# A transformer block on one core: the attention stage's turns in another order, scores in two halves, weight transposes in another bank

### Which function is being tuned?

```python
h = layernorm(x) * (1 + ca) + sa
K, Q, V = h @ Wk, h @ Wq, h @ Wv
attn = softmax(where(causal, Q @ K.T / sqrt(128), -inf)) @ V
x = x + ga * attn
h = layernorm(x) * (1 + cb) + sb
scores = sigmoid(h @ gate_w.T) + gate_bias            # 64 experts in 8 groups
# the 4 best groups, then the 6 best experts in them; their weights divided by their sum: comb
y = shared_expert(h) + sum_e comb[:, e] * (silu(h @ eg_w[e].T) * (h @ eu_w[e].T)) @ ed_w[e].T
out = x + gb * y
```

### What was edited?

The turns of all four engines are written in another order, so that `first_rows` and `key_side` of chunk i+1 stand in turn i ahead of the second half of the scores of chunk i; `scores` is called once for each batch element. The maxima of chunk i are taken in turn i, the residual of chunk i-1 stands first in VectorE's turn, and the first norm's statistics are taken two chunks ahead. The transposes of the weights (`comb_rows`) go to bank 1, which `key_side` uses, and stand one turn later; the last two stay in bank 5.

```diff
--- before.py
+++ after.py
@@ -255,7 +255,7 @@
         xnT_ps = [bank[0], bank[5]]
         g_ps, v_ps = bank[1], bank[2]
         attn_ps = [bank[3], bank[4]]
-        combT_ps, logit_ps, o_ps = bank[5], bank[6], bank[7]
+        combT_ps, logit_ps, o_ps = [bank[1]] * (NC_ - 2) + [bank[5]] * 2, bank[6], bank[7]
 
         gate_ps = [bank[0], bank[2]]
         up_ps = [bank[1], bank[3]]
@@ -458,17 +458,19 @@
                                         ALU.mult).then_inc(comb_done, 1)
 
             deviation(0, 0)
+            deviation(0, 1)
+            gate_values(0)
             for i in range(NC_ + 2):
+                if i >= 2:
+                    split_rows(i - 2)
                 if i + 1 < NC_:
-                    deviation(0, i + 1)
+                    gate_values(i + 1)
+                if 1 <= i <= NC_:
+                    deviation(1, i - 1)
+                if i + 2 < NC_:
+                    deviation(0, i + 2)
                 if i >= 4:
                     combine(i - 4)
-                if 1 <= i <= NC_:
-                    deviation(1, i - 1)
-                if i < NC_:
-                    gate_values(i)
-                if i >= 2:
-                    split_rows(i - 2)
             combine(NC_ - 2)
             for c in range(NC_):
                 shared_hidden(c)
@@ -543,7 +545,7 @@
                 for q in range(BPC):
                     act_e.wait_ge(max_done, BPC * c + q + 1)
                     wait(act_e, pT_mm, BPC * (c - 1) + q + 1)
-                    wait(act_e, x2_done, c)
+                    wait(act_e, rsum_done, c)
                     for r, w in enumerate((slice(0, P), slice(P, SW))):
                         ins = nc.scalar.activation(probs[:, q, w], attn_ps[q][:, w], ACT.Exp,
                                                    bias=neg_max[:, 2 * q + r:2 * q + r + 1],
@@ -574,7 +576,7 @@
                 act_e.wait_ge(combT_mm, c + 1)
                 if c >= 2:
                     act_e.wait_ge(comb_out[c % 2], 16 * (c // 2 + 1 - c % 2))
-                nc.scalar.activation(combT[:, c % 2, :], combT_ps[0:E, :], ACT.Copy,
+                nc.scalar.activation(combT[:, c % 2, :], combT_ps[c][0:E, :], ACT.Copy,
                                      accum_out=comb_sum[:, c:c + 1]).then_inc(combT_done, 1)
 
             def silu_step(at, c):
@@ -623,23 +625,26 @@
 
             act_e.wait_ge(qk_mm, 1)
             nc.scalar.activation(wqk[:], bank[3][:, 0:D], ACT.Copy, scale=float(D) ** -0.5).then_inc(wqk_ready, 1)
-            for i in range(NC_ + 2):
-                if i < NC_:
-                    modulated_rows(i)
+            modulated_rows(0)
+            key_side(0)
+            for i in range(NC_ + 3):
                 if 1 <= i <= NC_:
                     probabilities(i - 1)
+                if i >= 3:
+                    router_tanh(i - 3)
+                if 1 <= i <= NC_:
                     values(i - 1)
                     transposed_probabilities(i - 1)
-                if i < NC_:
-                    key_side(i)
-                if i >= 2:
+                if 2 <= i < NC_ + 2:
                     normalised(i - 2)
-                if i >= 2:
+                if i + 1 < NC_:
+                    modulated_rows(i + 1)
+                if 2 <= i < NC_ + 2:
                     expert_rows(i - 2)
-                if i >= 2:
-                    router_tanh(i - 2)
-                if i >= 4:
-                    comb_rows(i - 4)
+                if i >= 5:
+                    comb_rows(i - 5)
+                if i + 1 < NC_:
+                    key_side(i + 1)
             for c in range(NC_):
                 if c in COMB_BEFORE:
                     comb_rows(COMB_BEFORE[c])
@@ -700,6 +705,7 @@
                     pe.wait_ge(mod_copied, 2)
                 pe.wait_ge(hT_done, c + 1)
                 wait(pe, gT_done, c)
+                wait(pe, combT_done, c - 5)
                 nc.tensor.matmul(g_ps[:], wqk[:], hT[c % 2][:], start=True, stop=True).then_inc(g_mm, 1)
 
             def values(c):
@@ -710,22 +716,21 @@
                                            wv_g[c % 2][:, t // 2, :], start=True, stop=True)
                 ins.then_inc(v_mm, 1)
 
-            def scores(c):
-                if c == 0:
+            def scores(c, q):
+                if c == 0 and q == 0:
                     keep_warm(WARM_GAP)
                 pe.wait_ge(gT_done, c + 1)
                 g, h = gT[c % 2], hT[c % 2]
-                for q in range(BPC):
-                    wait(pe, pT_done, BPC * (c - 1) + q + 1)
-                    r0 = slice(SEQ * q, SEQ * q + P)
-                    r1 = slice(SEQ * q + P, SEQ * (q + 1))
-                    s = attn_ps[q]
-                    nc.tensor.matmul(s[:, 0:P], g[:, r0], h[:, r0], start=True, stop=False)
-                    nc.tensor.matmul(s[:, 0:P], ident[:], causal[:], start=False, stop=True)
-                    nc.tensor.matmul(s[:, P:2 * P], g[:, r1], h[:, r0], start=True, stop=True)
-                    nc.tensor.matmul(s[:, 2 * P:SW], g[:, r1], h[:, r1], start=True, stop=False)
-                    nc.tensor.matmul(s[:, 2 * P:SW], ident[:], causal[:], start=False,
-                                     stop=True).then_inc(s_mm, 1)
+                wait(pe, pT_done, BPC * (c - 1) + q + 1)
+                r0 = slice(SEQ * q, SEQ * q + P)
+                r1 = slice(SEQ * q + P, SEQ * (q + 1))
+                s = attn_ps[q]
+                nc.tensor.matmul(s[:, 0:P], g[:, r0], h[:, r0], start=True, stop=False)
+                nc.tensor.matmul(s[:, 0:P], ident[:], causal[:], start=False, stop=True)
+                nc.tensor.matmul(s[:, P:2 * P], g[:, r1], h[:, r0], start=True, stop=True)
+                nc.tensor.matmul(s[:, 2 * P:SW], g[:, r1], h[:, r1], start=True, stop=False)
+                nc.tensor.matmul(s[:, 2 * P:SW], ident[:], causal[:], start=False,
+                                 stop=True).then_inc(s_mm, 1)
 
             def transposed_probabilities(c):
                 for q in range(BPC):
@@ -751,7 +756,6 @@
                 ins.then_inc(o_mm, 1)
 
             def second_rows(c):
-                wait(pe, combT_done, c - 2)
                 wait(pe, h2T_done, c)
                 transposes(1, c)
 
@@ -766,10 +770,13 @@
 
             def comb_rows(c):
                 pe.wait_ge(comb_done, c + 1)
-                pe.wait_ge(h2T_done, min(c + 3, NC_))
+                if c < NC_ - 2:
+                    pe.wait_ge(gT_done, min(c + 6, NC_))
+                else:
+                    pe.wait_ge(h2T_done, NC_)
                 wait(pe, combT_done, c)
                 for t in range(TPC):
-                    ins = nc.tensor.transpose(combT_ps[0:E, t * P:(t + 1) * P], comb[:, t, :], ident[:])
+                    ins = nc.tensor.transpose(combT_ps[c][0:E, t * P:(t + 1) * P], comb[:, t, :], ident[:])
                 ins.then_inc(combT_mm, 1)
 
 
@@ -820,30 +827,36 @@
                                               ident[:])
                 ins.then_inc(yT_mm, 1)
 
-            for i in range(NC_ + 2):
-                if i < NC_:
-                    first_rows(i)
+            first_rows(0)
+            key_side(0)
+            for i in range(NC_ + 3):
+                if i >= 3:
+                    router(i - 3)
                 if 1 <= i <= NC_:
                     values(i - 1)
+                    transposed_probabilities(i - 1)
+                if 1 <= i <= NC_:
+                    attention_out(i - 1)
                 if i < NC_:
-                    key_side(i)
-                if 1 <= i <= NC_:
-                    transposed_probabilities(i - 1)
-                    attention_out(i - 1)
-                if i >= 2:
+                    scores(i, 0)
+                if i + 1 < NC_:
+                    first_rows(i + 1)
+                if 2 <= i < NC_ + 2:
                     second_rows(i - 2)
+                if i >= 5:
+                    comb_rows(i - 5)
+                if i + 1 < NC_:
+                    key_side(i + 1)
                 if i < NC_:
-                    scores(i)
-                if i >= 2:
-                    router(i - 2)
-                if i >= 4:
-                    comb_rows(i - 4)
+                    scores(i, 1)
 
 
 
             for c in range(NC_):
                 if c in COMB_BEFORE:
                     comb_rows(COMB_BEFORE[c])
+                if c == 0:
+                    pe.wait_ge(combT_done, NC_ - 2)
                 gate_up(-NC_, 0, c)
 
                 if c == FIRST_AT:
@@ -1037,6 +1050,10 @@
             link(clamp(ga_row[:], D))
             dve.sem_inc(ga_row_done, 1)
             link(clamp(modT[:, GB, :], BATCH))
+            sum_stats(0, 1)
+            mean_variance(0, 1)
+            variance_eps(0, 1)
+            normalised_rows(1)
 
             def split_pair(wd, u, n):
 
@@ -1081,30 +1098,30 @@
             for i in range(NC_ + 3):
 
 
-                a, b, r, d = i + 1, i - 1, i - 3, i - 4
```

(40 more changed lines are left out.)

### What does the profiler show before the change?

How to read it: one execution, slowest core, us unless ns; L and a number is a source line. 1 busy time by engine, 2 the same in 40 slices (tenths; PEclk the granted TensorE clock), 3 DMA queues, 4 the chain that set the end, 5 groups by cost and what they waited for, 6 DMA issues and landing times.

```text
span 364.3 us, 6276 instructions
## 1 busy us (share of the span) xinstructions
PE 330.8 (91%) x1623; PEld 251.5 (69%) x1623; DVE 311.0 (85%) x872; ACT 214.9 (59%) x452; POOL 222.1 (61%) x226
## 2 busy tenths in 40 slices
PE   8778868888668999999999999999999999999993
PEld 4567657776555667777777777777777777777661
DVE  3776799997796579999999999999999999999564
ACT  1355877666757756565665656565656656565441
POOL 3122366554474568685868777686858687877440
PEclk9999999999969999999999999999999999999998
DMA  4470000000001689192939476674939393855034
GB/s 130 129 186 0 3 1 14 17 1 18 14 16 30 149 162 211 34 216 57 213 76 184 102 150 136 116 169 83 196 56 226 80 198 77 175 113 117 0 104 130
DMA packets 24598, 37.26 MB, mean 102 GB/s; under 512 B 9968, under 2 KB 20352, under 8 KB 21248
## 3 DMA queue, kind: packets, MB, share of 16 engines
q1 hardware_dynamic: 24576, 37.00, 46.4%
HBM read 33.82 MB, written 3.17 MB: 102 GB/s over the span
## 4 chain that ended last, share of the span: by engine, by line
POOL 37%; issue 24%; PE 14%; ACT 11%; DVE 8%; DMA 3%; POOLq 1%; SPq 0%; ACTq 0%; DVEq 0%
POOL weighted L483 29%; ACT xn L521 3%; POOL wd_lo L493 2%; POOL gu_lo L491 2%; DVE hidden L1054 2%; ACT hid_hi L599 2%; ACT probs L548 2%; PE bank L805 2%; PE bank L763 2%; POOL gu_lo L489 2%; PE bank L689 1%; DMA ga_all<-ga_dram 1%; POOL rstd L420 1%; DMA x_all<-x 1%; PE bank L709 1%
## 5 line engine op out<-in xcount | busy, mean ns | idle before, releaser
L483 POOL TENSOR_TENSOR weighted<-silu,comb_b 128x512 f32<-128x512 f32 x104 | 135.4, 1302 | 58.9 <-ACT silu L584 58.7
L584 ACT ACTIVATE silu<-bank 128x512 f32<-128x512 f32 x112 | 67.0, 598 | 46.3 <-PE bank L787 45.9
L785 PE MATMUL bank<-h_hi,gu_lo 128*128 128x512 f32 x224 | 93.4, 417 | 0.3 <-issue 0.2
L1059 DVE TENSOR_TENSOR hid_lo<-hidden,hid_hi 128x512 fp32r<-128x512 f32 x98 | 81.6, 833 | 11.0 <-ACT hid_hi L599 3.2
L786 PE MATMUL bank<-h_lo,gu_hi 128*128 128x512 f32 x224 | 88.7, 396 | 0.0
L787 PE MATMUL bank<-h_hi,gu_hi 128*128 128x512 f32 x224 | 88.6, 395 | 0.0
L599 ACT CAST hid_hi<-hidden 128x512 fp32r<-128x512 f32 x98 | 61.0, 622 | 46.1 <-DVE hidden L1054 45.7
L1054 DVE TENSOR_TENSOR hidden<-bank,weighted 128x512 f32<-128x512 f32 x104 | 70.6, 679 | 6.9 <-POOL weighted L483 6.7
L1066 DVE TENSOR_TENSOR acc<-bank,acc 128x512 f32<-128x512 f32 x106 | 71.5, 675 | 0.1
L785 PEld LDWEIGHTS bank<-h_hi,gu_lo 128*128 128x128 f32 x224 | 42.2, 188 | 24.5 <-DVE hidden L1054 12.9
L787 PEld LDWEIGHTS bank<-h_hi,gu_hi 128*128 128x128 f32 x224 | 42.2, 188 | 10.2
(11 more groups left out here) (168 smaller groups left out, 484.4 us busy)
## 6 DMA issues: line engine op xcount, KB each, us to landing
comb_b<-comb_dram SPq DMA_DIRECT2D x52, 512.0 KB, 6.9
x_all<-x SPq DMA_DIRECT2D x8, 256.0 KB, 6.7
out<-y SPq DMA_DIRECT2D x8, 256.0 KB, 2.3
gu_raw<-w_gu SPq DMA_DIRECT2D x28, 64.0 KB, 4.0
comb_dram<-combT SPq DMA_DIRECT2D x8, 128.0 KB, 2.3
wd_raw<-w_down SPq DMA_DIRECT2D x26, 32.0 KB, 3.2
ga_all<-ga_dram SPq DMA_DIRECT2D x1, 768.0 KB, 6.3
wmod_sb<-wmod SPq DMA_DIRECT2D x1, 384.0 KB, 3.4
```

The source lines that it names most:

```text
L483: nc.gpsimd.tensor_tensor(weighted[c % 2][:], silu[c % 2][:], comb_b[u][:, chunk_cols(c)], ALU.mult).then_inc(weighted_done, 1)
L584: nc.scalar.activation(silu[c % 2][:], gate_ps[c % 2][:], ACT.Silu).then_inc(silu_done, 1)
L785: nc.tensor.matmul(dst[:], gu_lo[u][:, half, :], hi, start=True, stop=False)
L1059: v.tensor_tensor(hid_lo[c % 2][:], hidden[c % 2][:], hid_hi[c % 2][:], ALU.subtract).then_inc(low_done, 1)
```

### How long did it take before?

| | before |
|---|---|
| median of 3 runs | 368.67 us (366.77 to 369.05) |
| profiled execution, its own time | 366.13 us |
| its span | 364.3 us |
| busy in the span: TensorE / VectorE / ScalarE / GpSimd | 330.8 / 311.0 / 214.9 / 222.1 us |
| granted TensorE clock, mean | 0.986 of full speed |

### What did the forecast say?

It took VectorE's work to bound the full turns and the order itself the sparser ones. Gains of 6.5 us less 1.7 at the start and 2.5 at the end gave about 2.3 us, hence 366.0 us, between 362.5 and 369.5.

### Faster or slower?

The edit cost 1.9% of the run time.

| | before | after |
|---|---|---|
| median | 368.30 us (366.77 to 369.05, 4 runs) | 375.37 us (374.11 to 375.96, 4 runs) |
| ratio to before | | 1.0193, 95% interval 1.0149 to 1.0237 |
| profiled execution: own time, span | 366.13, 364.3 us | 374.11, 372.3 us |
| mean granted TensorE clock | 0.986 | 0.971 |

A forecast was written before the change was run, and what follows sets the result against it.

The forecast's parts named there:

- start: First turn: second half of chunk 0's scores waits for chunk 1's key side; 1.7 us lost.
- the turns: First stage between start and end: 1.2 us off full turns and 5.3 off early and late ones, 6.5 us gained.
- end of the stage: After chunk 7's residual: nearly all routing steps of two chunks now follow it; about 2.5 us given back.
- behind it: After the first stage: the later passes only shift, with no gain or loss.
- three full turns: First-stage turns bound by VectorE, busy 10.18 of 10.75 us: 0.4 us off each, 1.2 us.
- two early turns: Turns with little VectorE work, where the order is the bound: 8.2 us each, a gain of 2 x 1.4 us.
- two late ones: Late turns of the first stage, the first a full one before: 9.3 us each, gains of 1.45 and 1.1 us.
- a near risk: Second half's scores come after VectorE asks for maxima: 0.7 us in each of eight turns, 372.5 us; slower by over 1%: 0.08.
- The last turn: Second of the two late turns, from 81.27 us, 10.40 us before: 9.3 us, a gain of 1.1 us.

### Why was the prediction wrong?

It forecast 366.0 us in 362.5 to 369.5, faster; the kernel took 375.37. Its sum had three terms. Chunk 0's residual, chunk 7's residual and `act_any`, the first list of active experts, part the trace in the same way (before 22.82, 95.94 and 111.16 us; after 24.90, 97.72 and 117.70):

| term | forecast | measured |
|---|---|---|
| start | +1.7 us | +2.1 us |
| the turns | -6.5 us | -0.3 us |
| end of the stage | +2.5 us | +4.8 us |
| behind it | 0 | +1.4 us |

The measured terms add up to the 8.0 us between the two profiled executions; the medians are 7.1 us apart. Gains of further edits are given below by their ratio to the kernel before, which took 368.30 us beside the changed kernel and 367.0 to 368.2 beside the edits.

**The main cause.** The new order closes longer loops through several engines, in three places, and edits that open them take back the whole loss. The weights' transposes, now in the key side's PSUM bank and ahead of it, made two turns 1.2 us longer; with them behind the key side the kernel took 371.86 us, 2.7 us less by the ratio. At the end GpSimd's last but one `combine` stood behind the split of chunk 7's rows; with that turned round alone it took 372.48 us, 2.0 us less, and with both edits 370.08 us, 4.0 us less. In the first turn the second half of chunk 0's scores waited for chunk 1's key side; with chunk 0's scores whole as well it took 367.02 us against 367.03 before, 3.0 us less again, of which some 1.5 to 2 us remain between executions of an equal mean clock. What the three places share is that the next chunk's work stands inside this chunk's chain. VectorE, which takes its steps in order, stood still 14.5 us for the second half of the scores, in seven chunks, where 0.3 us stood before, while its waits for the residual and the sums of the probabilities fell from 9.5 to about 2 us. Those waits by themselves are not the loss: with the three edits 8.3 us of them are left and the time is level, and with whole scores in every turn they were gone and the kernel still took 373.11 us.

**The start,** the second half of chunk 0's scores behind chunk 1's key side, was right in kind and size. It varied with the clock: in the profile of both edits that key side took 2.08 us and not 1.13, and chunk 0's residual came another 1.4 us later.

**The turns** are the step that failed. The prediction took 0.4 us off each of three full turns, since VectorE was busy 10.18 of 10.75 us there, and gave 8.2 us to each of two early turns and 9.3 to each of two late ones, in which it held that the order was the bound. It bounded a turn by VectorE's work and by single waits that would go, and did not walk the loop that the new order makes. From `values` to `values` of the chunks:

| turns | before | forecast | after |
|---|---|---|---|
| two early (chunks 0 to 2) | 19.2 us | 16.4 | 19.0 |
| three (chunks 2 to 5) | 33.2 us | 32.0 | 34.4 |
| two late (chunks 5 to 7) | 21.2 us | 18.6 | 19.5 |

In the two early turns nearly the whole gain of 2.8 us stayed away. The critical chain there goes from one key side over the second half of the scores, the maxima, the probabilities, the attention output and the next first rows to the next key side, 9.09 us, with no bank and no low clock in it.

The turns from chunk 4's values to chunk 6's took 11.87 and 11.88 us, 1.1 us more than before each. There the loop runs from VectorE's last step (xn, the normalised rows) over first rows, ScalarE's hT, h2T and combT (its copies of the transposed hidden rows, second hidden rows and weights), the key side and the second half's scores back to VectorE's maxima. VectorE's work in such a turn is 10.15 us, so the 9.3 that was given to the second of them was out of reach in any case. What made the loop longer than that work is the bank: the key side's matmul waited 1.80 us for combT's copy. With the weights' transposes behind the key side, still in that bank, the two turns took 10.78 and 10.54 us, and the two late turns together 18.2, less than the 18.6 that were forecast. The prediction spoke of a near risk, the second half's scores behind ScalarE's hidden rows, at 0.7 us in each of eight turns, and gave a slower kernel a chance of 0.08. In the trace that wait was 1.6 to 3.6 us in each of seven. Its sum for this case does not come out either: eight times 0.7 us on 366.0 are 371.6, not 372.5. It never mentioned combT, though the diff has both the move to bank 1 and the wait that goes with it.

The turn from chunk 3's to chunk 4's values took 13.08 us. It holds the clearing of the accumulator and the split of the shared expert's weights on VectorE, which stood one turn earlier before. So it is to be set beside the 11.86 us of that earlier turn, and the two turns together are level, 22.5 us before and after. But TensorE waited 1.97 us for xn there, and its granted clock then fell to 0.5, which is the lower level of 1.2 GHz; the next key side took 2.08 us and not 1.12. With eight matmuls on zeros in that wait the clock stayed at 1.0, the turn took 11.51 us and the kernel 372.22, though its interval overlaps the changed kernel's. The prediction had no clock in it at all. The Trainium skill (TensorE: Matmul & The Clock Gate, Part 1) gives 426.7 ns from start to start for a matmul of 512 columns at the lower clock and 215.7 ns at the full one; the trace has 0.43 us and 0.23 to 0.24 us for the gate and up matmuls at 0.5 and at 1.0, so it agrees at the lower level and lies a little above at the full one.

The last turn, with no key side left in it, took 7.6 us and not 10.4, more than the 1.1 us that were forecast for it.

**The end** had the right sign and half the size. With the residual first and the routing behind it, 4.3 us and not 3.1 lie between chunk 7's residual and var_eps, the variance that its second norm needs. From that residual to `act_any` VectorE is busy 15.3 us of 20.0, before 13.4 of 15.2: 2.0 us are routing steps that stood ahead of it before, near the 2.5 that were forecast. The rest is waiting, and what the prediction overlooked there is GpSimd: its `combine` now stands behind its other steps of the turn, and the last but one stood behind the split of chunk 7's rows, which waits for ScalarE. VectorE waited 2.2 us for `combine`, in two places. With that `combine` ahead of the split alone the stretch took 18.3 and not 20.0 us. The granted clock was lower over this stretch too, 0.67 on average against 0.78 before; what that costs was not tried.

**Still open:** with all three edits `act_any` comes 1.6 us later than before in the trace and the time is level, inside an interval of 0.3% either way; the 1.4 us behind `act_any` were not taken apart. Whether more such moves would make the kernel faster than before was not tried. Each profile is one execution, and some began or ran with a lower clock than others, so the shares of the three places are less sure than their sum.

### What carries over to other kernels?

In a software pipeline written out by hand, the work of the busiest engine bounds a turn only if no loop through the other engines is longer: start at that engine's last step of a turn, walk every step up to the first one that it waits for in the next turn, and include what each engine does first because of its own order. Do so for the sparse turns as well, where the loop may not pass through the busiest engine's work at all. When a buffer gets a second tenant, such as the weights' transposes in the key side's bank, put the tenant that nobody waits for behind the one that closes the loop; here that alone was worth about 2.7 us of 7. Look also at the first and the last turns and at every engine's order in them, since a step that does no harm in the middle (the split ahead of `combine`) can hold up the end. And when two orders are compared turn by turn, check first that the turns hold the same work.

### What did the runs show of the hardware that was not expected?

The granted clock fell from 1.0 to 0.5 in the middle of a busy stage, after TensorE had waited 1.97 us for xn, transposed chunk 5's first rows for 1.06 us and waited 0.68 us again. It did not do so in every execution: after the same wait, 1.96 us, the kernel with all three edits kept 1.0 and a key side of 1.12 us, while five other profiles with that wait show the fall. That turn took 11.56 us with the clock kept and 13.23 with the fall, in two kernels that are equal in it. The loss is then not the wait but the slower matmuls behind it, which here stand in the loop. At the start, too, one and the same order of the first turn had chunk 1's key side at 1.13 us in one execution and at 2.08 in another.

The four instructions that write xn on VectorE take 1.12 us with GpSimd idle and 1.95 us beside GpSimd's `combine`:

```profile
33.00 1.12 DVE L947 TENSOR_SCALAR xn<-x_all,mean_var,rstd 128x128 f32<-128x128 f32 x4 [1.05 <-POOL rstd L420]
...
76.92 0.74 POOL L454 TENSOR_TENSOR comb<-masked,rest 128x256 f32<-128x256 f32 x1
76.99 1.95 DVE L947 TENSOR_SCALAR xn<-x_all,mean_var,rstd 128x128 f32<-128x128 f32 x4
```

The Trainium skill (SBUF — State Buffer, Terms) says that the two engines share a pair of ports which one holds for a whole instruction while the other is blocked; the trace agrees with a contention of that kind, 0.83 us, without showing the ports. It stands in three turns before (52.14, 62.79 and 73.43 us) and in two after (65.11 and 76.99 us), so it does not explain the loss.
